# A degree-9 polynomial in factors: squares on ScalarE in place of Horner steps on VectorE, with a new order of work

**Trace summary.** One profiled execution on the slowest core, in us unless ns is written; L12 is line 12 of the kernel. 1 busy time (PEld: TensorE's weight loads), 2 busy tenths in 40 slices (PEclk: granted clock), 3 DMA queues, 4 the chain that ended last, 5 costly groups with the idle time before them and its releaser, 6 DMA issues.

```text
span 258.1 us, 6135 instructions; the slowest of 8 cores (245.8 to 258.1 us)
## 1 busy us (share of the span) xinstructions
PE 210.7 (82%) x1889; PEld 130.7 (51%) x1889; DVE 188.4 (73%) x440; ACT 176.4 (68%) x339; POOL 157.1 (61%) x172
## 2 busy tenths in 40 slices
PE   0467899899999878687779596879997986989693
PEld 0343466365555555364374243555544656678471
DVE  0399646945899956899889999489679687675423
ACT  0466899999947736873787368899799482634541
POOL 4026687899898968863670427056996893042542
PEclk9999999999999968997999888899998996899998
DMA  5995400000000000000000000000000000000002
GB/s 128 261 351 160 75 5 0 0 3 0 3 3 0 0 3 1 1 4 0 0 4 0 0 1 0 4 0 3 1 3 3 4 0 5 3 3 3 0 0 85
DMA packets 9312, 7.20 MB, mean 28 GB/s; under 512 B 4736, under 2 KB 8512, under 8 KB 9280
## 3 DMA queue, kind: packets, MB, share of 16 engines
q1 hardware_dynamic: 9280, 6.81, 9.7%
HBM read 6.28 MB, written 0.52 MB: 26 GB/s over the span
## 4 chain that ended last, share of the span: by engine, by line
PE 49%; issue 16%; DVE 16%; ACT 11%; DMA 4%; POOL 3%; DVEq 1%; ACTq 0%; SPq 0%; POOLq 0%
PE bank L492 14%; PE bank L514 7%; PE bank L638 6%; DMA x<-x_in 4%; PE bank L684 3%; PE bank L1099 3%; PE bank L1077 2%; DVE xc_light L897 2%; DVE dt_s L829 2%; PE bank L620 2%; DVE statsF L422 2%; PE bank L972 2%; PE bank L1040 2%; ACT shared L983 2%; ACT xn_mixer L459 1%
## 5 line engine op out<-in xcount | busy, mean ns | idle before, releaser
L492 PE MATMUL bank<-shared,w12T 128*128 128x512 f16 x176 | 44.2, 399 | 3.0 <-DVE shared L577 1.6
L638 PE MATMUL bank<-xnT,wi 128*128 128x512 f16 x150 | 36.6, 389 | 2.6 <-DVE seam L870 2.2
L897 DVE SCALAR_TENSOR_TENSOR xc_light<-bank,cw,xc_light 128x509 f32<-128x509 f32 (+2 forms) x45 | 33.4, 742 | 0.1
L592 POOL TENSOR_TENSOR shared<-shared 128x512 f16<-128x512 f32 (+1 forms) x24 | 29.8, 1245 | 3.2 <-ACT shared L586 3.0
L810 POOL TENSOR_TENSOR xc_light<-xc_light,g 128x512 f32<-128x512 f32 x15 | 19.0, 1270 | 18.4 <-ACT g L804 18.4
L492 PEld LDWEIGHTS bank<-shared,w12T 128*128 128x128 f16 x176 | 17.3, 102 | 23.5 <-issue 8.3
L577 DVE SCALAR_TENSOR_TENSOR shared<-bank,shared 128x512 f32<-128x512 f32 (+1 forms) x24 | 16.4, 684 | 13.9 <-ACT shared L568 8.5
L514 PE MATMUL bank<-w3T,shared 128*128 128x256 f16 (+1 forms) x192 | 24.6, 278 | 0.0
L638 PEld LDWEIGHTS bank<-xnT,wi 128*128 128x128 f16 x150 | 14.4, 100 | 19.3 <-issue 5.9
L514 PEld LDWEIGHTS bank<-w3T,shared 128*128 128x128 f16 (+1 forms) x192 | 18.7, 99 | 6.2 <-issue 1.0
L1121 ACT ACTIVATE XB<-xdt 32x128 f32<-32x128 f32 x64 | 19.6, 307 | 1.7 <-PE bank L1077 1.0
(11 more groups left out here) (191 smaller groups left out, 514.0 us busy)
## 6 DMA issues: line engine op xcount, KB each, us to landing
x<-x_in SPq DMA_DIRECT2D x4, 512.0 KB, 11.9
xc<-W_in_in SPq DMA_DIRECT2D x1, 1344.0 KB, 14.1
M<-w1T_in SPq DMA_DIRECT2D x1, 704.0 KB, 6.2
dec<-w2T_in SPq DMA_DIRECT2D x1, 704.0 KB, 10.4
xu<-w3T_in SPq DMA_DIRECT2D x1, 640.0 KB, 11.4
wo<-W_out_in SPq DMA_DIRECT2D x1, 512.0 KB, 6.4
out<-x SPq DMA_DIRECT2D x2, 256.0 KB, 2.2
xu<-w3T_in SPq DMA_DIRECT2D x1, 64.0 KB, 11.2
```

The source lines that it names most:

```text
L492: ins = nc.tensor.matmul(dst[0:n, :], w12T[:, k, col:col + n], xsplit[f][j][:, k, 0:pass_tokens(f)], start=(k == 0 and j == 0), stop=(k == ...
L592: nc.gpsimd.tensor_tensor(low, src, high, ALU.subtract).then_inc(hlo_ready, 1)
L638: ins = nc.tensor.matmul(dst[:], wi16[jw][:, k, col:col + P], xnT[:, jx, k, :], start=(i == 0), stop=(i == len(PRODUCTS) - 1))
L897: ins = nc.vector.scalar_tensor_tensor(out=dst[:, shift:], in0=src[:, 0:UNIT - shift], scalar=cw[:, n, tap:tap + 1], in1=dst[:, shift:], o ...
```

**Starting point.**

| what | value |
|---|---|
| time, median of 3 runs | 257.86 us (255.34 to 258.67) |
| the profiled execution | 259.78 us |
| its span, slowest core (core 2) | 258.1 us |
| TensorE matmul busy | 210.7 us (82%) |
| VectorE busy | 188.4 us (73%) |
| ScalarE busy | 176.4 us (68%) |
| GpSimd busy | 157.1 us (61%) |
| chain that ended last | PE 49%, issue 16%, DVE 16%, ACT 11%, DMA 4% |

**Task.**

```python
def _L0_ffn_ref(x, w1, w2, w3):          # weights quantized to -1, 0, 1
    x1 = _bitlinear(x, w1)
    x2 = _bitlinear(x, w2)
    hidden = jax.nn.sigmoid(x1) * x2
    return _bitlinear(hidden, w3)
...
proj = hidden_states @ W_in * mup_vector
z, xBC, dt = jnp.split(proj, [D_SSM, D_SSM + CONV_DIM], axis=-1)
conv = conv_b + sum((conv_w[:, k] * xp[:, k:k + L] for k in range(K)))
xBC = jax.nn.silu(conv)
dt = jax.nn.softplus(dt + dt_bias).reshape(B, L, G, Hg)
dA = jnp.exp(dt * (-jnp.exp(A_log)).reshape(G, Hg))
...
state = state * dA_t[..., None, None] + (dt_t[..., None] * x_t)[..., None] * B_t[:, :, None, None, :]
y_t = jnp.einsum('bghps,bgs->bghp', state, C_t)
...
x = x + 0.5 * _L0_ffn_ref(_layernorm(x, axis=-1), ...)
x = x + _L0_attn_ref(_layernorm(x, axis=-1), ...)
x = x + 0.5 * _L0_ffn_ref(_layernorm(x, axis=-1), ...)
```

**Change tried.** The polynomial is written as its factors: one real root and four pairs of complex roots. ScalarE squares the shifted e once for each pair (`dts.u.4` to `dts.u.7`), into new buffers `dt_sq`; VectorE makes one product with the real factor and four steps of (square + constant) x product (`dts.u.8` to `dts.u.12`). GpSimd writes four columns of shifts among its first constants. The sign of the product is turned in the step that adds max(q, 0). The lists of `ORDER` for all engines are laid out anew; the part of VectorE's list around units 2 and 3 is shown.

```diff
 DEGREE = 9
 LOG1P = np.polynomial.Chebyshev.interpolate(lambda e: np.log1p(e) / e, DEGREE, domain=[0, 1]).convert(
-    kind=np.polynomial.Polynomial).coef
+    kind=np.polynomial.Polynomial)
+ROOTS = LOG1P.roots()
+PAIRS = sorted(((float(r.real), float(r.imag)) for r in ROOTS if r.imag > 1e-6), reverse=True)
+REAL_ROOT = float(min(ROOTS, key=lambda r: abs(r.imag)).real)
+LEAD = -float(LOG1P.coef[DEGREE])
+NSQ = DEGREE // 2
+assert len(PAIRS) == NSQ and LEAD > 0
+STRETCH = [math.sqrt(LEAD)] + [1.0] * (NSQ - 1)
...
-DTC = 10 + DEGREE
+DTC = 9 + DEGREE
...
-        xnlo.3.1 state.0 dts.3.0 w.1 dts.3.1 xwl.1.0 xwl.1.2 xwl.1.1 dts.3.5 dts.2.5 dts.3.6 dts.2.6 dts.3.7
-        dts.2.7 dts.3.8 dts.2.8 dts.3.9 conv.2.0.0 dts.3.10 dts.2.9 dts.3.11 dts.2.10 dts.3.12 dts.2.11 dts.3.13
-        dts.2.12 dts.3.14 dts.2.13 dts.3.15 xwl.1.3 dts.3.16 dts.2.14 dts.3.17 conv.2.0.1 conv.2.1.0 dts.3.18
-        conv.2.0.2 conv.2.1.1 conv.2.0.3 conv.2.2.0 conv.2.1.2 conv.2.1.3 conv.2.2.1 stack.1 conv.2.2.2
...
+        dts.1.16 conv.1.4.3 xnlo.3.0 xnlo.3.1 state.0 dts.3.0 dts.3.1 w.1 xwl.1.2 xwl.1.1 xwl.1.0 xwl.1.3
+        dts.3.8 dts.3.9 dts.3.10 dts.3.11 conv.2.0.0 dts.3.12 conv.2.0.1 dts.3.13 dts.3.14 conv.2.1.0 dts.3.15
+        dts.2.8 dts.3.16 dts.3.17 conv.2.1.1 dts.2.9 conv.2.0.2 stack.1 dts.2.10 conv.2.0.3 conv.2.1.2
+        conv.2.2.0 conv.2.1.3 dts.2.11 conv.2.2.1 conv.2.3.0 conv.2.2.2 dts.2.12 conv.2.3.1 dts.2.13 conv.2.2.3
...
+        dt_sq = [sb(f"dt_sq{o}", [P, NSQ, TILES, HEADS]) for o in range(2)]
+        shifts = sb("dt_shifts", [P, NSQ])
...
                 ins = nc.scalar.activation(dt_e[o][:], dt_e[o][:], ACT.Exp, scale=-1.0)
             else:
-                ins = nc.scalar.activation(dt_s[o][:], dt_e[o][:], ACT.Copy, scale=float(LOG1P[DEGREE]))
+                n = i - DT_EXP - 1
+                if u in (0, OWN) and n == 0:
+                    act.wait_ge(cst, FFN_CONST)
+                ins = nc.scalar.activation(dt_sq[o][:, n], dt_e[o][:], ACT.Square, scale=STRETCH[n],
+                                           bias=shifts[:, n:n + 1])
             ins.then_inc(dtc[o], 1)
...
+                elif i == last - 5 - NSQ:
+                    ins = eng.scalar_tensor_tensor(out=s[:], in0=e[:], scalar=-REAL_ROOT, in1=e[:],
+                                                         op0=ALU.add, op1=ALU.mult)
                 elif i < last - 4:
-                    ins = eng.scalar_tensor_tensor(out=s[:], in0=s[:], scalar=float(LOG1P[last - 5 - i]), in1=e[:],
+                    n = i - (last - 4 - NSQ)
+                    ins = eng.scalar_tensor_tensor(out=s[:], in0=dt_sq[o][:, n],
+                                                         scalar=(STRETCH[n] * PAIRS[n][1]) ** 2, in1=s[:],
                                                          op0=ALU.add, op1=ALU.mult)
                 elif i == last - 4:
                     if 0 < u < OWN:
                         eng.wait_ge(wtok_r, u)
                     ins = eng.scalar_tensor_tensor(out=dt[:], in0=q[:], scalar=0.0, in1=s[:],
-                                                         op0=ALU.max, op1=ALU.add)
+                                                         op0=ALU.max, op1=ALU.subtract)
...
+            for n in range(NSQ):
+                fp.memset(shifts[:, n:n + 1], -STRETCH[n] * PAIRS[n][0])
```

More of the change, by code:

```diff
@@ L9 @@
 from contextlib import ExitStack
+import math
 import numpy as np
@@ L78 @@
     "tensor": parsed("""
-        wsum.0 keep.0 wsum.1 keep.1 T.0.0 T.0.1 wsum.2 keep.2 up.0.0 T.1.0 T.1.1 up.0.1 up.0.2 up.0.3 wnorm.0.0 up.0.4 down.0.0 T.2.0 up.0.5 down.0.1 down.0.2 down.0.3 up.1.0 up.1.1 down.0.4 down.0.5 T.2.1 up.1.2 up.1.3 up.1.4 down.1.0 t.0.0 t.0.1 down.1.1 up.1.5 T.3.0 T.3.1 up.2.0 dt.0.0 c.0.0 c.0.1 down.1.2 up.2.1 down.1.3 c.0.2 up.2.2 down.1.4 down.1.5 up.2.3 c.0.3 up.2.4 down.2.0 up.2.5 down.2.1 down.2.2 up.3.0 c.0.4 up.3.1 up.3.2 down.2.3 t.1.0 up.3.3 down.2.4 t.1.1 down.2.5 seg.0.0 up.3.4 dt.1.0 X.0.0 X.0.1 X.0.2 up.3.5 X.0.3 c.1.0 c.1.1 down.3.0 c.1.2 down.3.1 down.3.2 down.3.3 down.3.4 down.3.5 t.2.0 B.0.0 c.1.3 t.2.1 c.1.4 ds.0.0 t.3.0 t.3.1 dt.2.0 seg.1.0 dt.3.0 X.1.0 X.1.1 X.1.2 B.1.0 X.1.3 c.2.0 c.2.1 c.2.2 c.2.3 c.2.4 ds.1.0 decays.0 decays.1 decays.2 decays.3 c.3.0 c.3.1 decays.4 decays.5 c.3.2 decays.6 decays.7 decays.8 decays.9 decays.10 decays.11 seg.2.0 decays.12 decays.13 decays.14 ct.2.0 c.3.3 decays.15 X.2.0 c.3.4 decays.16 X.2.1 B.2.0 decays.17 c.3.5 X.2.2 z.3.0 decays.18 X.2.3 z.3.1 z.3.2 xt.0 ds.2.0 bg.0 decays.19 yst.0 yoff.0 xt.1 tds.0 z.3.3 xt.2 bg.1 diag.0 tds.1 yst.1 yoff.1 turn.0 xt.3 bg.2 yst.2 diag.1 yoff.2 tds.2 turn.1 out.0 bg.3 diag.2 out.1 yst.3 turn.2 yoff.3 diag.3 out.2 T.4.0 T.4.1 turn.3 up.4.0 up.4.1 out.3 up.4.2 up.4.3 down.4.0 down.4.1 up.4.4 down.4.2 up.4.5 T.5.0 T.5.1 down.4.3 down.4.4 up.5.0 up.5.1 down.4.5 up.5.2 up.5.3 down.5.0 up.5.4 up.5.5 down.5.1 down.5.2 down.5.3 down.5.4 down.5.5
@@ new lines @@
+        wsum.0 wsum.1 T.0.0 T.0.1 keep.0 wsum.2 keep.1 keep.2 up.0.0 T.1.0 up.0.1 T.1.1 up.0.2 up.0.3 down.0.0
+        wnorm.0.0 up.0.4 down.0.1 up.0.5 down.0.2 up.1.0 down.0.3 up.1.1 T.2.0 T.2.1 down.0.4 up.1.2 down.0.5
+        up.1.3 up.1.4 down.1.0 T.3.0 up.1.5 down.1.1 down.1.2 up.2.0 down.1.3 up.2.1 t.0.0 t.0.1 down.1.4
+        down.1.5 T.3.1 up.2.2 dt.0.0 c.0.0 up.2.3 c.0.1 down.2.0 down.2.1 c.0.2 up.2.4 up.2.5 c.0.3 down.2.2
+        up.3.0 down.2.3 up.3.1 c.0.4 up.3.2 down.2.4 t.1.0 down.2.5 up.3.3 t.1.1 seg.0.0 up.3.4 dt.1.0 X.0.0
@@ new lines @@
+        X.0.1 down.3.0 X.0.2 X.0.3 up.3.5 c.1.0 c.1.1 down.3.1 down.3.2 c.1.2 down.3.3 down.3.4 B.0.0 down.3.5
+        c.1.3 t.2.0 c.1.4 t.2.1 ds.0.0 t.3.0 t.3.1 dt.2.0 seg.1.0 dt.3.0 X.1.0 X.1.1 X.1.2 B.1.0 X.1.3 c.2.0
+        c.2.1 c.2.2 c.2.3 c.2.4 decays.0 decays.1 decays.2 decays.3 ds.1.0 decays.4 decays.5 c.3.0 c.3.1
+        decays.6 decays.7 decays.8 ct.2.0 decays.9 decays.10 decays.11 decays.12 c.3.2 c.3.3 c.3.4 decays.13
+        c.3.5 seg.2.0 decays.14 B.2.0 decays.15 decays.16 decays.17 decays.18 X.2.0 z.3.0 X.2.1 X.2.2 X.2.3
@@ L80 @@
+        z.3.1 xt.0 bg.0 decays.19 ds.2.0 yoff.0 xt.1 yst.0 tds.0 z.3.2 xt.2 bg.1 diag.0 tds.1 yst.1 yoff.1 z.3.3
+        bg.2 xt.3 diag.1 turn.0 yst.2 tds.2 yoff.2 turn.1 out.0 diag.2 bg.3 turn.2 out.1 yst.3 yoff.3 out.2
+        diag.3 T.4.0 T.4.1 turn.3 up.4.0 up.4.1 out.3 up.4.2 up.4.3 down.4.0 up.4.4 down.4.1 down.4.2 up.4.5
+        down.4.3 T.5.0 T.5.1 down.4.4 up.5.0 up.5.1 down.4.5 up.5.2 up.5.3 down.5.0 up.5.4 up.5.5 down.5.1
+        down.5.2 down.5.3 down.5.4 down.5.5
     """),
     "vector": parsed("""
-        stats.F.0 thr.0 aggr.F.0 var.F.0 quant.0 thr.1 quant.1 stats.F.1 aggr.F.1 var.F.1 xlo.0.1 xlo.0.0 thr.2
@@ L83 @@
[L83 to L92, removed]
@@ L93 @@
-        conv.1.3.1 conv.1.3.2 dts.1.14 conv.1.4.1 conv.1.3.3 dts.1.16 dts.1.17 conv.1.4.2 conv.1.4.3 xnlo.3.0
-        xnlo.3.1 state.0 dts.3.0 w.1 dts.3.1 xwl.1.0 xwl.1.2 xwl.1.1 dts.3.5 dts.2.5 dts.3.6 dts.2.6 dts.3.7
-        dts.2.7 dts.3.8 dts.2.8 dts.3.9 conv.2.0.0 dts.3.10 dts.2.9 dts.3.11 dts.2.10 dts.3.12 dts.2.11 dts.3.13
-        dts.2.12 dts.3.14 dts.2.13 dts.3.15 xwl.1.3 dts.3.16 dts.2.14 dts.3.17 conv.2.0.1 conv.2.1.0 dts.3.18
-        conv.2.0.2 conv.2.1.1 conv.2.0.3 conv.2.2.0 conv.2.1.2 conv.2.1.3 conv.2.2.1 stack.1 conv.2.2.2
@@ L98 @@
[L98 to L106, removed]
+        stats.F.0 thr.0 aggr.F.0 var.F.0 quant.0 thr.1 stats.F.1 aggr.F.1 var.F.1 xlo.0.1 xlo.0.0 quant.1 thr.2
@@ new lines @@
+        quant.2 stats.F.2 hid.0.0 aggr.F.2 var.F.2 hid.0.1 stats.F.3 aggr.F.3 hid.0.2 var.F.3 hid.0.3 hid.0.4
+        winorm hid.0.5 setup hid.1.0 hid.1.1 hid.1.2 res.0 stats.M.0 hid.1.3 aggr.M.0 var.M.0 hid.1.4 hid.1.5
+        wilo.0 wilo.1 hid.2.0 res.1 hid.2.1 stats.M.1 aggr.M.1 conv.0.0.0 hid.2.2 conv.0.0.1 conv.0.0.2 var.M.1
+        conv.0.0.3 hid.2.3 conv.0.1.0 conv.0.1.1 conv.0.1.2 conv.0.1.3 dts.0.8 conv.0.2.0 dts.0.9 dts.0.10
+        dts.0.11 hid.2.4 conv.0.2.1 dts.0.12 hid.2.5 conv.0.2.2 conv.0.3.0 conv.0.2.3 dts.0.13 hid.3.0
@@ new lines @@
+        conv.0.3.1 conv.0.3.2 conv.0.3.3 dts.0.15 conv.0.4.0 dts.0.16 conv.0.4.1 hid.3.1 conv.0.4.2 conv.0.4.3
+        hid.3.2 res.2 stats.M.2 aggr.M.2 var.M.2 w.0 hid.3.3 xwl.0.0 xwl.0.1 xwl.0.2 xwl.0.3 hid.3.4 hid.3.5
+        conv.1.0.0 conv.1.0.1 conv.1.0.2 conv.1.1.0 conv.1.0.3 conv.1.1.1 conv.1.1.2 conv.1.1.3 dts.1.8
+        conv.1.2.0 dts.1.9 conv.1.2.1 conv.1.2.2 conv.1.2.3 dts.1.10 res.3 stats.M.3 aggr.M.3 dts.1.11 var.M.3
+        dts.1.12 conv.1.3.0 dts.1.13 conv.1.4.0 conv.1.3.1 conv.1.3.2 conv.1.3.3 conv.1.4.1 dts.1.15 conv.1.4.2
@@ new lines @@
+        dts.1.16 conv.1.4.3 xnlo.3.0 xnlo.3.1 state.0 dts.3.0 dts.3.1 w.1 xwl.1.2 xwl.1.1 xwl.1.0 xwl.1.3
+        dts.3.8 dts.3.9 dts.3.10 dts.3.11 conv.2.0.0 dts.3.12 conv.2.0.1 dts.3.13 dts.3.14 conv.2.1.0 dts.3.15
+        dts.2.8 dts.3.16 dts.3.17 conv.2.1.1 dts.2.9 conv.2.0.2 stack.1 dts.2.10 conv.2.0.3 conv.2.1.2
```

(41 more changed lines are left out.)

**Effect.** The edit saved 4.8% of the run time.

The kernel after the change takes 244.44 us (median of 4 runs, 243.81 to 246.91); the kernel before takes 257.31 us beside it (4 runs, 255.34 to 258.67). The ratio is 0.9523, with a 95% interval of 0.9431 to 0.9616: 4.8% faster. The prediction was 254 us, in a range of 249.5 to 257.5.

The account below looks back on a forecast made before the run. The prediction took VectorE to bound the kernel where the change acts. It added 2.5 + 1.4 = 3.9 us, some of it lost where TensorE limits again: 257.86 - 3.9 = about 254 us, range 249.5 to 257.5.

Parts of the forecast that it names:

- What VectorE saves: Four of nine `dt_s` passes lost in each of four units: 16 passes, 5.4 us by spacing, 7.7 by the mean.
- What ScalarE gains: Three more passes of about 0.41 us a unit on ScalarE, 4.9 us in all, where it has room.
- The term of 2.5 us at units 2 and 3: At 136 us: M goes ahead of both units' passes, unit 3's chain shortens by four links; some 2.5 us saved.
- The term of 1.4 us at units 0 and 1: Four passes of 0.34 us saved in each unit, about half hidden by TensorE's own work and other waits: 1.4 us.
- The way to the other side: New order delays sigmoids and bank copies behind ScalarE's squares, and TensorE by some 5 us more than is gained: 259 us.

Follow-up runs that it names:

- the new order in the first part alone: Kernel before with the factored polynomial, in the new order until all engines have done the same steps in both orders, then the old order: 255.63 us, ratio 0.9813.

**Why the prediction was wrong.**

The direction was right and the size was not: 254 us were forecast, 244.44 were measured, a gain of 12.9 us in place of 3.9. Most of the chance, 0.6, lay on a change within 2%.

**The main cause.** The change is faster because the dt chains lost 16 VectorE passes in an order that hangs TensorE directly on those chains. In the new order these passes alone are worth 14.7 us: with Horner's nine steps it took 259.1 us (1.0152 of before), with a polynomial of degree 5, which has the five steps of the change and no squares, 244.41 us (0.9525). That is more than the passes' own length, 16 x 0.42 = 6.7 us, because TensorE's banks are freed behind them and because some of them were held while GpSimd instructions ran. The two halves of the change are worth little apart: the factors in the order of before gave a ratio of 0.9867, the new order with nine steps 1.0152, both together 0.9523. If they had multiplied, 0.9867 x 1.0152 = 1.0017 would have come out. What the old order would give with 16 passes fewer and no squares was not measured, so how much of the difference between the orders is the place of the squares stays open.

**What VectorE saves.** The forecast took 5.4 us for 16 passes by their spacing in a run, 7.7 by their mean length. The steps' busy time fell by 7.9 us (17.3 to 9.4), near the upper bound. The median pass took 0.418 us, the mean 0.514: some passes waited for GpSimd, and fewer passes meet it less often. The total was sized well enough; what the held passes cost the engines that wait was not (below).

**What ScalarE gains.** Three passes of 0.41 us a unit were forecast, 4.9 us in all. A square took 0.502 us, not 0.41, so ScalarE gained 16 x 0.502 - 4 x 0.409 = 6.4 us. The Trainium skill, page "ScalarE: Activation LUTs", section "What ACT_TABLE_LOAD costs", says that each operand given as a column of 128 values adds about 93 ns to an ACTIVATE. The trace agrees: the square takes such a column as its shift and costs 0.093 us more than the product without one (502 against 409 ns). It did not matter in the new order, where the version without squares took 244.41 us against 244.44. It mattered in the old one: eight squares in a row held VectorE for 1.78 us, and an eviction that stood behind them held it for 2.45 more.

**The term of 2.5 us at units 2 and 3.** The forecast gave 2.5 us to putting M, an operand of a state product for which TensorE waited 2.71 us, ahead of the chains of units 2 and 3, and to a shorter chain of unit 3, the core's own. The place was right and the size was not. From unit 1's token weights to the first decay the kernel before took 16.7 us (15.0 on two cores whose clock did not fall there) and the changed one 9.9, by the medians of the cores: 6.8 us, of which 2.7 are paid back until the scan's first block product (41.1 to 43.8 us), as work that stood ahead of the decays comes after them. With the factors in the old order the same stretch took 16.7 us, so the shorter chain alone, with its squares in a row, gave nothing there. The forecast saw that M and the own unit's chain move ahead, but priced only one idle stretch of TensorE.

**The term of 1.4 us at units 0 and 1.** This step failed most. It priced the eight passes saved there at their spacing of 0.34 us and took half as hidden; up to unit 1's token weights the change gained 6.1 us (130.4 to 124.3). What it put at nothing is that passes are held. In the kernel before, seven of eight cores had a step of 2.41 us in unit 1's chain (2408 ns was the largest in the forecast's own rows), and the steps of that chain together took 3.2 to 3.8 us more than at the usual 0.42 us each; after the change no step took over 0.90 us.

What that is worth shows on cores with the same instructions: in the kernel before with matmuls of no use in TensorE's idle places, the stretch from unit 0's token weights to unit 1's took 35.8 us where steps were held and 31.7 on the one core where none was, both with the clock at 2.4 GHz. That core had all nine steps and nearly the changed kernel's time (31.5 us at that clock). So the hold is worth some 4 of the 6.1 us, by estimate (35.8 - 31.7), and having four steps fewer adds next to nothing there otherwise. With the factors in the old order no step was held either and the stretch took 32.0 us at that clock, but unit 0's token weights came 2.2 us later than before (95.5 us against 93.3), which the new order avoids (92.8). So the factors alone gave 2.8 of the 6.1 us, the new order another 3.3. With nine steps in place of five the new order is 9.6 us slower up to unit 1's weights (133.9), because the projection's banks are freed behind unit 1's chain: TensorE waited 5.4 us in one piece for the seam, which stood behind a step held for 2.59 us and one for 1.30.

**The sum.** The forecast added savings as if the new order were worth only what it moves at one place. For the factors alone the sum came near, 257.31 x (1 - 0.9867) = 3.4 us against 3.9 forecast, but by luck: 2.5 of the 3.9 us belong to the new order, which that kernel lacks, and what it gained lay up to unit 1's token weights. The sum left out that passes are held, and that in the new order 16 passes bring about twice their length.

**The clock, which the forecast left out.** TensorE's granted clock was 1.2 GHz for 12.4 us a core before, between 40 us and 8 us ahead of the end, and for 3.8 us after. Medians of the cores' spans fell by 8.7 us (250.2 to 241.5); the rest of the 12.9 lies in the slowest core's distance from the median one, which was 3.4 us in the middle of sixteen further executions of before and 1.9 in the four after the change. How much of the 12.9 us the clock alone is worth stays open, but it is not most of it. Matmuls of no use put into the idle places of before brought the time at 1.2 GHz down to 6.0 us a core and left the kernel's time at a ratio of 1.0002. Four cores of that kernel had no time at 1.2 GHz in these bounds and took 247.1 to 248.8 us; two such cores after the change took 240.2 and 241.3. That is some 7 us between cores at the same clock, of which the fills may account for a part.

**The way to the other side.** Squares in ScalarE's queue that hold up TensorE by 5 us did not come to pass; with the factors in the old order squares held VectorE up, for 1.78 and 2.45 us, and the kernel was 1.3% faster all the same.

**What to carry to other kernels.**

An instruction's price is not its length but what stands behind it and what holds it: taking the same 16 passes away brought 3.4 us in one order, with squares on ScalarE in their place, and 14.7 in the other, with none. Where the mean of a group of passes lies well above its median, as 0.514 above 0.418 us here, find the few that are held and ask what waits behind them before pricing any at the median. So when a chain is shortened, lay the order out anew for the shorter chain, and when a change holds both, forecast the two together, since neither alone tells what they bring. Look at each engine for the bank or buffer that is freed behind the chain, since with nine steps in the new order that wait was as long as the wait for the chain's own result (5.4 and 5.2 us).

**What the runs showed of the hardware.**

**A VectorE pass can be held over two GpSimd instructions.** In the kernel before, on its slowest core, one step of 128 x 256 numbers took 2.42 us, where the median is 0.418. GpSimd's rows there (timeline), and the step in the chain that ended last:

```profile
108.65 2.45 POOL L592 TENSOR_TENSOR shared<-shared 128x512 f16<-128x512 f32 x2
111.06 1.26 POOL L810 TENSOR_TENSOR xc_light<-xc_light,g 128x512 f32<-128x512 f32 x1
```

```profile
110.20 2.42 DVE dt_s L829
```

The step began at 110.20, while GpSimd's second subtraction ran to 111.10, and ended at 112.62, 0.3 us after the product that followed it (112.32). The Trainium skill, page "SBUF — State Buffer", section "Who interferes with whom", says that a VectorE instruction with two SBUF inputs contends with a GpSimd instruction that reads SBUF, that the shared ports are an exclusive lock, and that the order of issue decides who blocks. The trace agrees, with 2.42 us in place of 0.418. The step also missed its turn between the two GpSimd instructions, and in the new order with nine Horner steps another did the same, on all eight cores (2.57 to 2.59 us). In before one core of eight had no such step: there unit 1's token weights came at 125.8 us, and at 127.7 to 134.7 on the others.

**Equal work, different clocks.** In the run with the new order in the first part alone, eight cores did the same instructions; the one whose clock stayed at 2.4 GHz took 242.5 us and one with a mean granted clock of 0.966 took 249.0. The second had 17.1 us at 1.2 GHz between 40 us and 8 us before its end. The slowest core sets the metric; that fewer idle stretches would gain twice, in the median core and in the spread between cores, is argued here and not measured.
